# Split parts written straight into the stacks of products, raw attention sums in the residual's row order, rows of the maxima issued by SyncE

## The edit

The six parts of a tile are written by twelve DMAs from SBUF into SBUF, each part to every eighth row of one side of the stack; both batches of a tile share a slot (rows 0 to 63 and 64 to 127), so the four slots hold four tiles. `stacks` and `rden_dram` are gone. The rows of x and ctx come in an order changed outside the kernel, ctx is read once, and the value product writes 32 columns a head (sums, ones, zeros) so that `att_raw` is half as large and holds numerator and denominator in the residual's order; VectorE takes the reciprocal of all 128x256 denominators and GpSimd multiplies. The sums have two buffers. The maxima are split in two parts, not three, and SyncE issues the DMA of their rows. Layer norm, router and scatter of a tile run one step earlier, and the pipeline has one step less. The expert stage and the final sums are not touched.

```diff
-MROW = 96
-MB_PARTS = 3
+MROW = 62
+MB_PARTS = 2
+ORDER = (0, 2, 4, 6, 1, 3, 5, 7)
...
-    stacks = nc.dram_tensor("stacks", [NT, 2 * NPROD, P, L], BF16, kind="Internal").ap()
-    att_raw = nc.dram_tensor("att_raw", [NB * 2, P, L], F32, kind="Internal").ap()
-    rden_dram = nc.dram_tensor("rden_dram", [NB * HEADS, L], F32, kind="Internal").ap()
+    att_raw = nc.dram_tensor("att_raw", [NB, P, L], F32, kind="Internal").ap()
...
-        cs = area[:, 0:512].rearrange("p (s l) -> p s l", s=2)
-        cv = area[:, 512:1024].rearrange("p (s l) -> p s l", s=2)
+        ctx = area[:, 0:1024].rearrange("p (s l) -> p s l", s=4)
+        qf = area[:, 3072:3328]
+        kr = area[:, 3328:3584]
+        osb = area[:, 3584:4096].rearrange("p (s l) -> p s l", s=2)
...
-        vt = work[:, 4096:5120].rearrange("p (s c j v) -> p s c j v", s=2, c=2, j=PAIRS)
-        osb = work[:, 5120:5632]
-        qf = work[:, 5632:5888]
-        kr = work[:, 5888:6144]
-        parts = work[:, 6144:7680].bitcast(BF16).rearrange("p (s n l) -> p s n l", s=2, n=2 * MB_PARTS)
+        vt = work[:, 4096:6144].rearrange("p (s c j v) -> p s c j v", s=2, c=2, j=PAIRS)
+        vt_flat = work[:, 4096:6144].rearrange("p (s c f) -> p s c f", s=2, c=2)
+        nd = work[:, 6144:7168].rearrange("p (s two l) -> p s two l", s=2, two=2)
+        parts = work[:, 7168:8704].bitcast(BF16).rearrange("p (s n l) -> p s n l", s=2, n=6)
         Q3, Q2, Q1, K1, K2, K3 = range(6)
+        SIDES = ((Q3, Q2, Q1, Q2, Q1, Q1), (K1, K1, K1, K2, K2, K3))
...
+            return rows[P * u:P * (u + 1)]
...
-            def stack_read(s, u, uh, r, b):
-                sp.wait_ge(parts_out[r], 48 * (uh + 1))
-                wait(sp, s, S["scores_T"], PAIRS * (u - 2) + HEADS * (b + 1))
-                src = stacks[bass.ds(u, 1)].rearrange("o (two i) (d a) l -> (o i d) two a l", two=2, a=PAIRS)
-                slot = 2 * r + b
-                sp.dma_start(stk[0:STK, slot], src[:, :, HEADS * b:HEADS * (b + 1)]).then_inc(stk_in[slot], 16)
+            def stack_load(u, side):
+                slot = u % 4
+                sp.wait_ge(S["split_ready"], u + 1)
+                if u >= 4:
+                    sp.wait_ge(S["scores_T"], PAIRS * (u - 3))
+                for n, part in enumerate(SIDES[side]):
+                    sp.dma_start(stk[n::DH, slot, side], parts[:, u % 2, part]).then_inc(stk_in[slot], 16)
...
-            def sums_out(s, b):
-                if s.on(1) if b else s.on(2):
-                    n = 2 * s.tile(0)[0] + b - 3
-                    sp.wait_ge(S["o_copied"], n + 1)
-                    sp.dma_start(att_raw[bass.ds(2 * n, 2)].rearrange("a p l -> p a l"),
-                                 osb[:].rearrange("p (a l) -> p a l", a=2)).then_inc(o_out, 16)
+            def max_rows(n):
+                slot, lo = n // 2 % 4, 64 * (n % 2) + MROW
+                sp.wait_ge(S["m_T_copied"], n + 1)
+                sp.dma_start(stk[lo:lo + MB_PARTS, slot, 0], mT[:, n % 2]).then_inc(mrow_in[slot], 16)
+            def sums_out(u, b):
+                n = 2 * u + b
+                sp.wait_ge(S["o_copied"], n + 1)
+                sp.dma_start(att_raw[n], osb[:, b]).then_inc(o_out[b], 16)
+            def sums_in(u, b):
+                r = u % 2
+                sp.wait_ge(o_out[b], 16 * (u + 1))
+                if u >= 2:
+                    sp.wait_ge(S["x1_ready"], u - 1)
+                src = att_raw[2 * u + b].rearrange("(h two d) l -> two d h l", two=2, d=DH)
+                for two in range(2):
+                    sp.dma_start(nd[64 * b:64 * (b + 1), r, two], src[two]).then_inc(nd_in[r], 16)
...
-                if s.on(3):
-                    u, uh, r = s.tile(3)
-                    sp.wait_ge(S["rden_ready"], u + 1)
-                    to = rden_dram[bass.ds(16 * u, 16)].rearrange("a (s i) -> (a s) i", s=8)
-                    sp.dma_start(to, rden[:, r]).then_inc(S["rd_out"], 16)
-                if s.on(0):
-                    stack_read(s, *s.tile(0), 1)
+                t = 2 * s.half + s.odd
+                if s.on(-3):
+                    u = t + 3
+                    if u >= 4:
+                        sp.wait_ge(S["v_T"], u - 3)
+                    sp.dma_start(ctx[:, u % 4], tile_rows(ctx_rows, u)).then_inc(ctx_in[u % 4], 16)
+                if s.on(-1):
+                    if t == -1:
+                        sp.wait_ge(S["stacks_set"], 2)
+                    stack_load(t + 1, 0)
                 if t == 0:
                     for v in range(4, NT):
                         sp.dma_start(xs[:, v], tile_rows(x_rows, v)).then_inc(S["x_in_late"], 16)
-                if s.on(-2) and (s.loop or t > -2):
-                    u, uh, r = s.tile(-2)
-                    wait(sp, s, S["rem_ready"], u - 1)
-                    sp.dma_start(cs[:, r], tile_rows(ctx_rows, u)).then_inc(cs_in[r], 16)
+                if s.on(1):
+                    max_rows(2 * t - 1)
+                if s.on(2):
+                    sums_out(t - 2, 1)
                 if s.on(-1):
-                    u, uh, r = s.tile(-1)
-                    wait(sp, s, S["v_T"], u - 1)
-                    sp.dma_start(cv[:, r], ctx_rows[bass.ds(P * u, P)]).then_inc(cv_in[r], 16)
-                if t == NT + 1:
-                    slot_bias(1, 0)
+                    stack_load(t + 1, 1)
+                if s.on(2):
+                    sums_in(t - 2, 1)
+                if s.on(0):
+                    max_rows(2 * t)
                 if s.on(1):
-                    sp.wait_ge(S["m_T_copied"], 2 * s.tile(0)[0])
-                sums_out(s, 0)
-                if s.on(3):
-                    u, uh, r = s.tile(3)
-                    sp.wait_ge(S["rd_out"], 16 * (u + 1))
-                    wait(sp, s, S["x1_ready"], u)
-                    src = rden_dram[bass.ds(16 * u, 16)].unsqueeze(0).to_broadcast([DH, 16, L])
-                    sp.dma_start(rdb[:], src).then_inc(rdb_in, 16)
-                if s.on(-1):
-                    u, uh, r = s.tile(-1)
-                    sp.wait_ge(S["split_ready"], u + 1)
-                    to = stacks[bass.ds(u, 1)].rearrange("o n p l -> p (o n) l")
-                    for first, step, part, n in ((1, 2, Q3, 6), (2, 4, Q1, 3), (0, 4, Q2, 3)):
-                        sp.dma_start(to[:, first:first + step * (n - 1) + 1:step],
-                                     parts[:, r, part:part + n]).then_inc(parts_out[r], 16)
-                if t == NT:
-                    slot_bias(0, 0)
-                if t == NT + 1:
-                    slot_bias(1, 1)
-                if s.on(2):
-                    u, uh, r = s.tile(2)
-                    sp.wait_ge(o_out, 32 * (u + 1))
-                    src = att_raw[bass.ds(4 * u, 4)].rearrange("a (j r) l -> r (a j) l", r=32)
-                    wait(sp, s, S["rden_ready"], u - 1)
-                    sp.dma_start(den[:, r], src[DH].rearrange("a (s i) -> a s i", s=8)).then_inc(nat_in[r], 16)
-                    wait(sp, s, S["x1_ready"], u - 1)
-                    sp.dma_start(nat[:, r], src[0:DH]).then_inc(nat_in[r], 16)
-                if t == NT + 1:
-                    slot_bias(2, 0)
-                if t == NT + 2:
-                    slot_bias(2, 1)
-                    sp.wait_ge(sc_out[(NT - 3) % 2], 16 * TOPK * ((NT - 3) // 2 + 1))
-                    bias_load(bias_dn, down_b, 0, 4)
-                    slot_bias(3, 0)
-                    slot_bias(3, 1)
-                if s.on(-1):
-                    if t == -1:
-                        sp.wait_ge(S["stacks_set"], 2)
-                    stack_read(s, *s.tile(-1), 0)
-                if t == NT:
-                    slot_bias(0, 1)
+                    sums_out(t - 1, 0)
                 if s.on(0):
-                    expert = s.tile(0)[0]
-                    if s.loop or expert > 0:
-                        sp.wait_ge(S["m_T_copied"], 2 * expert + 1)
+                    expert = t
+                    if expert > 0:
+                        sp.wait_ge(mrow_in[t % 4], 16 * (2 * (t // 4) + 1))
                     sp.dma_start(wgu[:, expert], gate_up[expert].rearrange("(c p) f -> p c f", p=P)).then_inc(S["w_in"], 16)
                     sp.dma_start(wdn[:, expert], down[expert].rearrange("(c p) f -> p c f", p=P)).then_inc(S["w_in"], 16)
+                if s.on(1):
+                    sums_in(t - 1, 0)
...
+                nc.gpsimd.memset(vt[:, :, :, :, 2 * DH:4 * DH], 0.0)
...
-                link = chain(pool, S["mpart_link"], 3, n)
+                link = chain(pool, S["mpart_link"], 1, n)
                 wait(pool, s, S["m_T"], n - 1)
                 link(nc.gpsimd.tensor_copy(mpart[:, b, 0], mx[:, b]))
-                link(nc.gpsimd.tensor_tensor(mrem[:, b], mx[:, b], mpart[:, b, 0], ALU.subtract))
-                link(nc.gpsimd.tensor_copy(mpart[:, b, 1], mrem[:, b]))
-                nc.gpsimd.tensor_tensor(mpart[:, b, 2], mrem[:, b], mpart[:, b, 1], ALU.subtract).then_inc(S["mpart_ready"], 1)
```

(156 more changed lines are left out.)

58 lines of the change are left out of this document (22 added, 36 removed).

## The computation

```python
# x, ctx: (32, 64, 256) float32; 8 heads, 8 channels a head, 16 experts, 4 of them for each row
x = x + tanh(g_xattn) * attention(layernorm(x), ctx, ctx, gamma)
x = x + tanh(g_ffn) * moe(layernorm(x), router_w, router_b, gate_up, gate_up_b, down, down_b)

def attention(q, k, v, gamma):            # channels are split over heads
    qk = einsum('bhdq,bhdl->bhql', qh, kh) / sqrt(8)      # 256 x 256 for each (batch, head)
    return gamma * einsum('bhql,bhdl->bhdq', softmax(qk), vh)

def moe(h, ...):
    top_val, top_idx = top_k(h @ router_w.T + router_b, 4); weights = softmax(top_val)
    out = sum over the 4 experts of weight * (((up + 1) * gate * sigmoid(1.702 * gate)) @ down + down_b)
```

## Baseline

| what | before |
|---|---|
| time, median of 3 | 654.88 us (652.3 to 654.93) |
| the profiled execution's own time | 648.73 us |
| its span | 646.9 us |
| busy in the span: TensorE matmul, VectorE, ScalarE, GpSimd | 505.1, 456.2, 282.3, 259.1 us |
| stretch 80 to 340 us (attention): matmul, VectorE, ScalarE, GpSimd busy | 208.13, 182.15, 161.83, 144.07 us |
| the same stretch: granted TensorE clock, DMA share, GB/s | 0.91, 0.77, 220 |
| stretch 390 to 620 us (experts): matmul, VectorE busy | 214.17, 176.51 us |
| DMA traffic of the whole run | 105.57 MB |

### Profiler output for the unedited kernel

How to read it: one execution, slowest core, us unless ns; L and a number is a source line. 1 busy time by engine, 2 the same in 40 slices (tenths; PEclk the granted TensorE clock), 3 DMA queues, 4 the chain that set the end, 5 groups by cost and what they waited for, 6 DMA issues and landing times.

```text
span 646.9 us, 13257 instructions
## 1 busy us (share of the span) xinstructions
PE 505.1 (78%) x3204; PEld 273.9 (42%) x3205; DVE 456.2 (71%) x1275; ACT 282.3 (44%) x674; POOL 259.1 (40%) x426
## 2 busy tenths in 40 slices
PE   0468868988789798889714899999999999999300
PEld 0133434444344343444311466665666556656200
DVE  3457657678778787777336578878778777887396
ACT  2136756666567676766600333333333333333100
POOL 7222234455556666644555033333333333333200
PEclk9999889788989999999955899999999999999855
DMA  3778888678778989686565222222222222231296
GB/s 121 197 198 240 228 259 188 186 226 225 215 216 237 257 233 259 188 237 185 199 213 167 68 87 90 82 74 87 79 89 78 84 84 77 90 93 42 68 346 235
DMA packets 97083, 105.57 MB, mean 163 GB/s; under 512 B 14585, under 2 KB 84240, under 8 KB 97040
## 3 DMA queue, kind: packets, MB, share of 16 engines
q1 hardware_dynamic: 88544, 87.34, 47.9%
q0 software_dynamic: 6864, 17.32, 7.9%
q10 hardware_dynamic: 1632, 0.39, 0.3%
HBM read 61.62 MB, written 44.97 MB: 165 GB/s over the span
## 4 chain that ended last, share of the span: by engine, by line
PE 53%; DMA 23%; DVE 7%; POOL 6%; issue 5%; SPq 3%; ACT 2%; ACTq 0%; DVEq 0%; POOLq 0%
PE bank L1009 20%; PE bank L1028 10%; DMA area<-mT 9%; PE bank L920 6%; PE bank L901 6%; PE bank L932 4%; DMA area<-in_ctx 3%; DMA xd<-pay,slots 3%; DVE xs L876 3%; DMA att_raw<-work 3%; POOL xd L502 3%; PE bank L1019 3%; PE bank L1038 2%; SPq L329 1%; DMA stacks<-work 1%
## 5 line engine op out<-in xcount | busy, mean ns | idle before, releaser
L735 DVE TENSOR_REDUCE mx<-bank 128x2 f32<-128x512 f32 x256 | 171.6, 684 | 71.0 <-PE bank L932 65.1
L582 ACT ACTIVATE work<-bank 128x512 f32<-128x512 f32 x256 | 149.6, 604 | 88.3 <-PE bank L920 87.1
L1009 PE MATMUL bank<-wgu,work 128*128 x316 | 151.7, 603 | 2.1 <-ACT work L652 1.6
L557 POOL DMA_INDIRECT yd<-work,idxc x79 | 77.4, 980 | 179.3 <-DVE work L859 175.8
L920 PE MATMUL bank<-area 128*128 128x256 bf16 x512 | 105.0, 290 | 34.6 <-DMA area<-mT 27.3
L932 PE MATMUL bank<-area 96*128 96x256 bf16 x512 | 107.9, 296 | 13.0 <-DMA area<-stacks 11.1
L901 PE MATMUL bank<-work 128*16 128x256 f32 x1024 | 84.4, 404 | 2.7 <-issue 1.8
L1028 PE MATMUL bank<-wdn,work 128*128 x316 | 81.6, 381 | 1.9 <-ACT work L664 1.9
L920 PEld LDWEIGHTS bank<-area 128*128 128x128 bf16 x512 | 35.1, 99 | 108.4 <-ACT work L582 62.0
L502 POOL DMA_INDIRECT xd<-pay,slots x64 | 64.9, 1014 | 24.0 <-issue 12.4
L652 ACT COPY work<-bank 128x256 f32<-128x256 f32 x79 | 29.4, 373 | 103.1 <-PE bank L1019 103.1
(11 more groups left out here) (137 smaller groups left out, 529.6 us busy)
## 6 DMA issues: line engine op xcount, KB each, us to landing
area<-stacks SPq DMA_DIRECT2D x32, 384.0 KB, 5.3
work<-xd SPq DMA_DIRECT2D x79, 136.0 KB, 2.1
wgu<-in_L_ffn_gate_up_proj SPq DMA_DIRECT2D x16, 512.0 KB, 5.7
att_raw<-work SPq DMA_DIRECT2D x32, 256.0 KB
area<-yd SPq DMA_DIRECT2D x16, 512.0 KB, 8.5
stacks<-work SPq DMA_DIRECT2D x16, 384.0 KB, 3.9
stacks<-work SPq DMA_DIRECT2D x32, 192.0 KB, 4.0
area<-in_ctx SPq DMA_DIRECT2D x32, 128.0 KB, 6.9
```

The source lines that it names most:

```text
L557: nc.gpsimd.indirect_dma_start(out=yd, out_offset=IndexOnAxis(idxc[:, slot:slot + 1], 0), in_=ysb[:, slot], in_offset=None, bounds_check=T ...
L582: nc.scalar.activation(prob[:, j], ST[j % 2][:], ACT.Exp, scale=SCALE).then_inc(S["exp_ready"], 1)
L735: nc.vector.tensor_reduce(mx[:, b, 2 * j:2 * j + 2], S1[j % 2][:].rearrange("p (c l) -> p c l", c=2), AX.X, ALU.max).then_inc(S["max_ready ...
L1009: ins = nc.tensor.matmul(GU[slot % 2][:], xT[:, slot % 2, c * P:(c + 1) * P], wgu[:, e, c], start=(c == 0), stop=(c == HC - 1))
```

## On the chip

Run time went up by 11.8%.

The changed kernel takes 730.16 us (median of 4 runs, 726.74 to 732.99) against 653.59 us before: a ratio of 1.118, 95% interval 1.111 to 1.126. The forecast was 625 us, faster. The profiled execution took 730.82 us, its span is 729.1 us.

The account below looks back on a forecast made before the run. No attention engine is full; short waits in a ring of TensorE, VectorE and ScalarE, and late DMAs, set a step. Waits -23, ScalarE -5, start and end -9, reciprocal +7 make -30 us: 625 us, range 606 to 648.

Parts of the forecast that it names:

- The slower way that the prediction named: Attention: maxima rows in SyncE's order 2 us late twice a tile, 64 us lost, about 690 us; chance of slower 0.13.
- The 23 us of waits that were to go: Attention: TensorE's waits for maxima rows and stacks, ScalarE's for the single sums buffer; 30 us together, 23 us counted as saved.
- a ring of engines: Attention: short waits among TensorE, VectorE and ScalarE, with late DMAs, set a step; no engine is full.
- The 5 us for ScalarE's shorter copy: Attention: ScalarE's copy of the sums halves (580 ns now) and it issues no more DMAs, 5 us saved.
- The reciprocal: Attention, VectorE: grows from 32 to 256 columns, 345 ns to 1.7 us; 0.4 us a tile, 7 us added.
- Start and end: First stack without the DRAM trip, one step less at the end, shorter way for denominators; 9 us saved together.

## Review

### Why the prediction was wrong

**The main cause: half-row score matmuls held TensorE at its lower clock through the attention.** The change puts both batches of a tile into one slot, so that each score matmul contracts over 62 or 64 rows in place of 96 or 128. The prediction priced that at nothing: its sum leaves TensorE's matmuls at their old durations, does not use the granted clock of 0.91, and no rival names it. That is the step that failed. What was measured: the second-score matmul went from a median of 273 ns to 417 ns, the granted clock from 80 to 340 us from 0.91 to 0.55, and the attention from 279.0 to 373.5 us, 94.5 us more, while the rest of the span became 12.3 us shorter. Cutting the rows to 61 and 64 in the kernel before, and nothing else, made it 764.1 us (1.177 times). Giving both score matmuls of the changed kernel 128 rows, with as many instructions, DMAs and columns (the rows of the maxima went to a tile of their own), took it from 730 to 636.1 us. So this one property is enough to make the loss and, taken away, removes all of it.

**It is not that a narrow matmul is slower.** At the upper level of the clock the shortest take 266 ns with 64 rows and 269 ns with 128; at the lower a whole step takes 2.18 us with 61 and 64 rows and 2.19 us with 96 and 128. With 61 and 64 rows in the kernel before, the value product, whose 128 rows nobody touched, slowed too, from a median of 389 to 631 ns. The Trainium skill, *TensorE: Matmul & The Clock Gate*, "Why this matters for your kernels", says that a single matmul with a contraction of 32 takes the same time as one of 128; the traces agree, for 64 rows. That makes narrow matmuls look free, which is the trap: the loss is in the clock, and every matmul of the stage pays it.

**It is not idleness.** The clock does fall behind gaps, in both kernels: in the one before behind waits of up to 3.3 us for the rows of the maxima, in the changed one behind a gap at 70 to 72 us and shorter ones before 93 and 131 us. The difference is what follows. The kernel before fell at 93 us and had 1.00 again from 100 to 102 us; the changed one stays at 0.50 from 134 to 340 us, 94% busy. With 61 and 64 rows in the kernel before, TensorE is 100% busy from 80 to 340 us and stays at the lower pace. The Trainium skill, *TensorE: Matmul & The Clock Gate*, "Part 1: The HAM clock gate", has the clock follow how busy the engine has been. Read as busy time, that rule would have brought it back in both and given about the 636 us; the measurements decide against that reading. Nor need the rows do useful work: the rows that the first of these edits took away (61 to 95 of the first scores, 64 to 127 of the second) held zeros on the side of q, apart from three with the maxima that it moved down, and without them the 764 us came about.

**The slower way that the prediction named did not happen.** It feared that the rows of the maxima, now issued by SyncE behind six DMAs of a stack, would come late. Between 80 and 380 us SyncE waits 81 us in all for ScalarE's copy at that place and TensorE never waits for these rows. The kernel is slower, but for another reason.

**The 23 us of waits that were to go: the waits went, the time did not.** In the changed kernel with 128 rows in both score matmuls, where the clock is up again, TensorE's wait for the rows of the maxima from 80 to 300 us is 0.5 us in place of 19.6, and none is left for the stacks in place of 5.8. Yet the scores take 279.8 us against 279.0. In the same 220 us TensorE waits 29.9 us for VectorE's maxima, GpSimd's parts of the maxima and VectorE's routing, and it is idle for 32.7 us, against 33.4 before. So a second step failed: to subtract one engine's waits from a ring of engines. Other waits filled the place of those that went. The 5 us for ScalarE's shorter copy do not show in the scores either; no run takes them by themselves.

**The reciprocal** was sized rightly (1.74 us measured, 1.7 estimated), its cost was put at 7 us. With 32 columns in place of 256 the kernel with 128 rows took 633.6 in place of 636.1 us, 2.4 us less; their ratios to the kernel before, 0.973 and 0.979, have intervals of 0.009 to either side, so the runs neither confirm the 7 us nor rule them out.

**Start and end** were put at 9 us; measured between the two traces: 6.4 us to the first second score, 2.3 us between attention and experts, 3.6 us at the end, 12.3 us together. That is what is left of the change once the clock is up: with 128 rows the span is 634.9 us against 646.9, 12.0 us less, with the scores as long as before.

### What to carry to other kernels

Before you pack two small contractions into one slot, or cut the rows of matmuls that make up a stage, ask whether TensorE's clock will stay up there: find the duration of the same matmul at both levels in the trace, and read the busy share and the granted clock together. A TensorE that is over 90% busy with matmuls half again as long as they were is at the lower clock, and wider matmuls over rows of zeros can be the faster choice. And before you subtract a wait from a ring of engines, ask which wait stands next.

### What the runs showed of the hardware

- Rows and clock, score matmuls of 256 columns. 61 and 64 rows never left the lower level in the attention (764 us). 66 and 69 rows did so in part (724 us; the upper level from 146 to 172 us, for one). 96 and 128 rows mostly had the upper (granted 0.91, 653 us). The changed kernel with 62 and 64 rows (730 us) reached the upper level in short stretches until 130 us; its value product has 32 columns in place of 16, which may be why, but that was not isolated.
- Zeros count: with 96 and 128 rows, of which only 48 and 51 hold parts of q or of the maxima, the clock was up; with those rows of zeros left out it was down.
- The record of the granted clock can be wrong: 1.00 for the whole attention of the kernel with 61 and 64 rows, where the matmuls take 417 ns as at 0.50; 1.00 from 41 to 140 us of the kernel with 66 and 69 rows, where 555 matmuls pass in 99 us, against 546 in 96 us where it reads 0.50; and in the changed kernel 1.00 from 20 to 50 us at means of 408 to 410 ns. In all three the record is wrong ahead of its first fall. The Trainium skill, *TensorE: Matmul & The Clock Gate*, "Seeing it yourself", warns that the trace's records of the clock have been observed to be unreliable; this case agrees. The durations and the pace of like matmuls are the safer reading.
- Pairs of 126-row and 62-row matmuls that alternate start 0.54 us apart, pairs of 64 and 62 rows and pairs of 128 and 96 rows 0.40 us, all at the lower clock. In the first case the weight load of the pair behind starts only with its matmul (0.01 us ahead, 0.21 us in the second). The reason was not tried by itself.
